# The last mixer tile goes ahead of all closing rows, with its unread state left out and a third gate-row buffer

## What was changed

The order of the last steps changes, and some work is left out:

- `head` of tile 15 comes right after `turn` of tile 14, ahead of the last expert's `gu`; before, it came after the unit with `gu` 22, `dn` 21 and after `tail` of tile 12.
- All closing rows come after `sum` of tile 15. Group 1 is split in halves between VectorE and GpSimd and comes last of all; group 0 stays with VectorE, group 2 with GpSimd. Gate rows are loaded in the order 0, 2, 3, 1, and tiles 12 to 14 are stored at once.
- In the last tile of each sequence (7 and 15) the product for the new state, its factors, its scaled sources and the addition to `S` are left out (`keeps`).
- Gate rows have three buffers instead of two (`FY_RING`), with three rows of zeros and three spare rows of DRAM for unused slots.
- On GpSimd, the last scatter and the old state's decay for tile 14 come after the first level of tile 15's sources, and tile 15's own-token products come after all its levels.
- In `mid` of tile 15 VectorE does all four scalings ahead of the additions. For tile 14 the sum of squares is made by four small matmuls instead of a VectorE reduction.

```diff
+FY_RING = 3
+SQ_BY_PE = TILES - 2
+SCALE_ORDER = [0, 2, 1]
+FIN_PARTS = [("DVE", 0, 0, GT), ("DVE", 1, 0, 2), ("POOL", 1, 2, GT), ("POOL", 2, 0, GT)]
 TAIL_STEPS = {("tail", LAST - 1): [("rn", 0, 0), ("bring", 0, 0), ("bring", 1, 0)],
               ("head", LAST + 2): [("bring", 2, 0), ("bring", 3, 0)],
+              ("turn", LAST + 2): [("head", LAST + 3, 0)],
               ("tail", LAST): [("bring", 4, 0), ("bring", 5, 0)],
-              ("head", LAST + 3): [("bring", 6, 0)],
-              ("tail", LAST + 1): [("rn", 1, 0), *(("scale", g, 0) for g in range(FIN)),
-                                   *(("load", g, 0) for g in range(FIN + 1))],
-              ("tail", LAST + 2): [("rn", 2, 0)],
-              ("norm", LAST + 2): [("fin", 0, 0)],
-              ("mid", LAST + 3): [("fin", FIN - 1, 0)],
-              ("sum", LAST + 3): [*(("fin", g, 0) for g in range(1, FIN - 1)), *(("last", LAST + c, 0) for c in range(FIN))],
-              ("tail", LAST + 3): [("rn", 3, 0), ("last", LAST + FIN, 0)]}
+              ("sum", LAST + 1): [("bring", 6, 0)],
+              ("tail", LAST + 1): [("load", g, 0) for g in (0, 2, 3, 1)],
+              ("norm", LAST + 2): [("scale", g, 0) for g in SCALE_ORDER],
+              ("tail", LAST + 2): [("rn", 1, 0), ("rn", 2, 0)],
+              ("sum", LAST + 3): [("fin", 0, 0), ("fin", 2, 0), *(("last", LAST + c, 0) for c in range(FIN))],
+              ("tail", LAST + 3): [("rn", 3, 0), ("last", LAST + FIN, 0), ("fin", 1, 0)]}
...
-        steps += [("head", t + 1, 0)] + [("pair", t + 1, 0)] * (u % 2)
+        steps += [("head", t + 1, 0)] * (t + 2 < TILES) + [("pair", t + 1, 0)] * (u % 2)
...
-        FY = [part(DM) for _ in range(2)]
+        FY = [part(DM) for _ in range(FY_RING)]
...
+        def keeps(t):
+
+            return t % TB < TB - 1
...
             def sources(t):
...
-                nc.gpsimd.tensor_tensor(
-                    out=E2[par][:, SUF, :], in0=E[:, SUF, par, :], in1=heads_of(DT, t), op=ALU.mult).then_inc(e2_ready, 1)
+                if keeps(t):
+                    nc.gpsimd.tensor_tensor(out=E2[par][:, SUF, :], in0=E[:, SUF, par, :], in1=heads_of(DT, t),
+                                            op=ALU.mult).then_inc(e2_ready, 1)
...
                     scaled(j)
                     if j == 0 and t == TILES - 1:
-                        own_tokens(t)
-                pool.wait_ge(e2_ready, 4 * t + 1)
-                scaled(SUF)
+                        scatter(NT - 1)
+                        old_state(t - 1)
+                if keeps(t):
+                    pool.wait_ge(e2_ready, slots_before(t) + 1)
+                    scaled(SUF)
...
                 if kind == "mid":
-                    u = t % TB
-
-                    if u > 0:
-                        pool.wait_ge(d_moved, d_of("mid", t - 1, news(t - 1)))
-                        nc.gpsimd.tensor_tensor(
-                            out=S1.rearrange("p (a h) -> p a h", a=HD), in0=S.rearrange("p (a h) -> p a h", a=HD),
-                            in1=ETOT[t // 2 % 2][:, par, :].unsqueeze(1).to_broadcast([P, HD, HEADS]),
-                            op=ALU.mult).then_inc(s1_ready, 1)
+                    if 0 < t % TB < TB - 1 and t + 2 < TILES:
+                        old_state(t)
                     if t + 1 < TILES:
                         sources(t + 1)
-                        if t + 1 < TILES - 1:
-                            own_tokens(t + 1)
+                        own_tokens(t + 1)
...
-                    if t > 1:
-                        dve.wait_ge(g_scattered[par], 16 * (t // 2))
-                    nc.vector.scalar_tensor_tensor(out=FY[par], in0=TZ, scalar=1.0, in1=OC,
+                    if t >= FY_RING:
+                        dve.wait_ge(g_scattered[t % FY_RING], 16 * (t // FY_RING))
+                    nc.vector.scalar_tensor_tensor(out=FY[t % FY_RING], in0=TZ, scalar=1.0, in1=OC,
```

More of the change, by code:

```diff
@@ L215, in schedule @@
         out.append((kind, t, i, a, d))
-        a, d = a + CHUNKS[kind][0], d + CHUNKS[kind][1] - (kind == "mid" and t % TB == 0)
+        a, d = a + CHUNKS[kind][0], d + CHUNKS[kind][1] - (kind == "mid" and t % TB in (0, TB - 1))
     return out, place, a, d
@@ L322, in mixer_moe_kernel @@
         O = [O_FLAT[:, i * DM:(i + 1) * DM] for i in range(GT)]
-        ZERO1 = O_FLAT[:, 0:XW]
+        UNUSED = [ZERO, *(O_FLAT[:, n * XW:(n + 1) * XW] for n in range(FY_RING - 1))]
         SPP = part(GT * HEADS)
@@ L396, in mixer_moe_kernel @@
         last_chain, last_made = sems("last_chain last_made")
-        fin_chain, fin_made = ([sem(f"fin_{n}{g}") for g in range(FIN)] for n in ("chain", "made"))
+        fin_chain = [sem(f"fin_chain{n}") for n in range(len(FIN_PARTS))]
+        fin_made = [sem(f"fin_made{g}") for g in range(FIN)]
         block = ctx.enter_context(nc.Block())
@@ L501, in _ @@
             sp.wait_ge(zero_made, 1)
[L502 to L504 removed]
+            for slot, unused in enumerate(UNUSED):
+                n = (NT + FY_RING - 1 - slot) // FY_RING
+                sp.dma_start(xs_tiles[:, slot::FY_RING, :],
+                             unused.unsqueeze(1).to_broadcast([P, n, XW])).then_inc(slots_zeroed, 16)
             def sort_rows(t):
@@ L570, in sp_step @@
                     if t == 0:
-                        for par in range(2):
-                            sp.wait_ge(g_scattered[par], 16 * ((NT + 1 - par) // 2))
+                        for slot in range(FY_RING):
+                            sp.wait_ge(g_scattered[slot], 16 * ((NT + FY_RING - 1 - slot) // FY_RING))
                     g = t
@@ L576, in sp_step @@
                 if kind == "last" and t == LAST:
[L577 to L581, removed]
+                    store_fin(0)
+                    store_fin(2)
+                if kind == "last" and t == LAST + FIN - 1:
+                    store_last(LAST, LAST + FIN)
+                if kind == "last" and t == TILES - 1:
+                    store_last(TILES - 1, TILES)
+                if kind == "fin" and t == 1:
+                    store_fin(1)
             for s in STEPS[FIRST:]:
                 sp_step(*s)
-            store_last(TILES - 1)
-            sp.wait_ge(z_stored, 16 * (FIN + GT))
+            sp.wait_ge(z_stored, 16 * (FIN + 2))
         @block.gpsimd
         def _(pool):
[L592 to L597, removed]
+            for slot, unused in enumerate(UNUSED):
+                nc.gpsimd.memset(unused[:, 0:DM], 0.0)
+                nc.gpsimd.memset(unused[:, DM:DM + 1], float(TOK + slot))
+                ins = nc.gpsimd.memset(unused[:, DM + 1:XW], 0.0)
+            ins.then_inc(zero_made, 1)
             nc.gpsimd.memset(MHALF[:, :], -0.5)
@@ L615, in _ @@
             pool.wait_ge(routed, 1)
[L616 removed]
+            pool.wait_ge(slots_zeroed, 16 * FY_RING)
             pool.wait_ge(xn_ready, GROUPS)
@@ L692, in carry, with scatter @@
                         nc.gpsimd.tensor_tensor(out=CARRY[:, :, 0:n], in0=CARRY[:, :, 0:n], in1=to, op=ALU.add).then_inc(carry_chain, 1)
+            def scatter(k):
+                pool.wait_ge(token_kept, k + 1)
+                pool.wait_ge(fy_made, k + 1)
+                pool.indirect_dma_start(
+                    out=g_dram, out_offset=bass.IndirectOffsetOnAxis(ap=TOKENS[:, k:k + 1], axis=0),
+                    in_=FY[k % FY_RING], in_offset=None).then_inc(g_scattered[k % FY_RING], 16)
             def pool_step(kind, t, i, a, d):
@@ L702, in pool_step @@
                     carry(t // GT + 2)
[L703 to L715, removed]
+                if kind == "fy" and t < NT - 1:
+                    scatter(t)
+                if kind == "fin":
+                    for n, (engine, g, lo, hi) in enumerate(FIN_PARTS):
+                        if engine == "POOL" and g == t:
+                            pool.wait_ge(o_scaled, SCALE_ORDER.index(g) + 1)
+                            pool.wait_ge(g_back[g], 16)
+                            pool.wait_ge(x_back[g], 16)
+                            zx, zo, zg = ZX[g][:, lo:hi, :], ZO[g][:, lo:hi, :], ZG[g][:, lo:hi, :]
+                            nc.gpsimd.tensor_tensor(out=zg, in0=zo, in1=zg, op=ALU.mult).then_inc(fin_chain[n], 1)
+                            pool.wait_ge(fin_chain[n], 1)
+                            nc.gpsimd.tensor_tensor(out=zx, in0=zx, in1=zg, op=ALU.add).then_inc(fin_made[g], 1)
                 if kind == "rn":
@@ L1271, in extra @@
                                 rates(2 * later + t % GT // 2)
-                    scale(0)
-                    extra(0)
+                    final = t == TILES - 1
+                    if final:
+                        for c in range(OFF + 1):
+                            scale(c)
+                    else:
+                        scale(0)
+                        extra(0)
                     add(1)
-                    scale(1)
+                    if not final:
+                        scale(1)
                     add(2)
@@ L1279, in dve_step @@
```

(15 more changed lines are left out.)

76 lines of the change are left out of this document (48 added, 28 removed).

## The computation

```python
xn = layernorm(x)
# mixer
gate, xBC, dt = split(xn @ in_proj_w.T)            # 512, 768, 64 columns
xs, B, C = split(silu(causal_conv4(xBC)))          # 512, 128, 128 columns
dt = softplus(dt + dt_bias)
y = ssd(xs * dt, -exp(A_log) * dt, B, C) + D * xs  # linear recurrence over a sequence
hg = y * silu(gate)
s = (hg * rsqrt(mean(hg * hg) + eps) * norm_w) @ out_proj_w.T
# experts: the one with the largest sigmoid(xn @ router_w), times that value p
g = silu(p * ((silu(xn @ gate_w[e]) * (xn @ up_w[e])) @ down_w[e]))
out = x + s * g
```

## Baseline

| | kernel before |
|---|---|
| median of 3 runs | 450.09 us (449.55 to 450.25) |
| the profiled execution's own time | 448.01 us |
| its span in the profile | 446.2 us |
| TensorE busy | 380.4 us (85%) |
| VectorE busy | 306.1 us (69%) |
| GpSimd busy | 227.1 us (51%) |
| ScalarE busy | 191.1 us (43%) |
| closing group 2 on GpSimd (L713, L715) | 2.35 and 2.00 us |

### One profiled run, no edit

One profiled execution on the slowest core, in us unless ns is written; L12 is line 12 of the kernel. 1 busy time (PEld: TensorE's weight loads), 2 busy tenths in 40 slices (PEclk: granted clock), 3 DMA queues, 4 the chain that ended last, 5 costly groups with the idle time before them and its releaser, 6 DMA issues. The chain is left out here.

```text
span 446.2 us, 7146 instructions
## 1 busy us (share of the span) xinstructions
PE 380.4 (85%) x2296; PEld 312.1 (70%) x2296; DVE 306.1 (69%) x616; ACT 191.1 (43%) x474; POOL 227.1 (51%) x284
## 2 busy tenths in 40 slices
PE   0885965774999999988999999998999999999453
PEld 0653643634878797957788968877788899999442
DVE  5736956766849385969757467879764667584696
ACT  1335865162272634363363553453455332533511
POOL 3200178875354190744655561907382655937980
PEclk9999889785999999999999999999999999999786
DMA  8960025582344756734664545754675656967934
GB/s 280 309 154 0 13 107 177 165 302 76 109 142 145 240 182 210 252 107 165 200 192 173 183 176 182 224 154 150 219 230 204 193 201 196 317 194 260 255 119 142
DMA packets 56469, 81.40 MB, mean 182 GB/s; under 512 B 5136, under 2 KB 34832, under 8 KB 56304
## 3 DMA queue, kind: packets, MB, share of 16 engines
q1 hardware_dynamic: 54560, 75.82, 53.8%
q0 software_dynamic: 1872, 5.13, 3.1%
HBM read 64.37 MB, written 16.56 MB: 181 GB/s over the span
## 5 line engine op out<-in xcount | busy, mean ns | idle before, releaser
L1064 PEld LDWEIGHTS BANK<-ARENA 128*128 128x128 f32 x736 | 87.7, 197 | 19.3 <-ACT ARENA L900 7.1
L1064 PE MATMUL BANK<-ARENA 128*128 128x128 f32 x736 | 89.0, 281 | 12.5 <-ACT ARENA L900 6.8
L633 POOL TENSOR_TENSOR ARENA<-ARENA 128x512 f32<-128x512 f32 x64 | 83.0, 1308 | 3.8
L1197 DVE SCALAR_TENSOR_TENSOR ARENA<-BANK,CONVC,ARENA 128x511 f32<-128x511 f32 (+2 forms) x72 | 53.7, 748 | 38.5 <-ACT ARENA L749 21.4
L706 POOL DMA_INDIRECT gate_rows<-ARENA x23 | 22.8, 989 | 108.4 <-DVE ARENA L1313 60.4
L966 PE MATMUL BANK<-ARENA,W_MAIN 128*128 128x512 f32 x160 | 74.7, 613 | 0.0
L1018 PE MATMUL BANK<-ARENA 128*128 128x128 f32 x384 | 50.1, 289 | 10.5 <-POOL ARENA L633 9.9
L1018 PEld LDWEIGHTS BANK<-ARENA 128*128 128x128 f32 x384 | 48.7, 203 | 12.8 <-issue 9.1
L966 PEld LDWEIGHTS BANK<-ARENA,W_MAIN 128*128 128x128 f32 x160 | 31.0, 200 | 34.9 <-issue 34.9
L1119 DVE TENSOR_TENSOR ARENA<-ARENA,BANK 128x256 f32<-128x256 f32 (+1 forms) x110 | 49.4, 449 | 6.8 <-POOL ARENA L674 2.9
L1119 DVE TENSOR_TENSOR BANK<-BANK,ARENA 128x512 f32<-128x512 f32 x62 | 42.9, 693 | 3.8 <-ACT ARENA L913 3.8
(11 more groups left out here) (126 smaller groups left out, 621.1 us busy)
## 6 DMA issues: line engine op xcount, KB each, us to landing
ARENA<-source_rows SPq DMA_DIRECT2D x96, 144.0 KB, 3.3
ARENA<-in_w_gate SPq DMA_DIRECT2D x23, 512.0 KB, 3.9
ARENA<-in_w_up SPq DMA_DIRECT2D x23, 512.0 KB, 4.8
ARENA<-in_w_down SPq DMA_DIRECT2D x23, 512.0 KB, 5.8
source_rows<-ARENA SPq DMA_DIRECT2D x16, 288.0 KB, 3.9
ARENA<-in_x SPq DMA_DIRECT2D x8, 512.0 KB, 6.1
ARENA<-x_by_expert SPq DMA_DIRECT2D x23, 129.0 KB, 5.5
ARENA<-gate_rows SPq DMA_DIRECT2D x4, 512.0 KB, 8.7
```

The lines of the kernel that those rows point to most:

```text
L633: nc.gpsimd.tensor_tensor(out=rows, in0=E2[par][:, slot, :].unsqueeze(1).to_broadcast([P, HD, HEADS]), in1=rows, op=ALU.mult).then_inc(x_s ...
L1064: ins = nc.tensor.matmul(bank[:, f * P:(f + 1) * P], lhsT=WEXP[:, slot, at:at + P], rhs=FXT[par][:, j, :], start=(j == 0), stop=(j == DK - 1))
L1197: ins = nc.vector.scalar_tensor_tensor(out=acc[:, off:], in0=bank[:, 0:GW - off], scalar=CONVC[:, blk, j:j + 1], in1=acc[:, off:], op0=ALU ...
```

## Expected

The prediction took the end to be bound by a chain through tile 15, not an engine. The tile 8.7 us earlier, less 2.8 us given back, nets 5.9 us: 444.2 us, between 441.0 and 447.8.

## Timing with the edit

Change in run time: -0.58%.

Over 20 runs of each the changed kernel takes 447.40 us (median; 445.18 us is its fastest) and the kernel before 450.14 us; the ratio is 0.9942, with a 95% interval of 0.9919 to 0.9965. Ratios leave out runs that count as slow, here 452.30 and 478.07 us of the changed kernel, while the medians and numbers of runs include them. So the change is worth 2.6 us (0.0058 of 450.14), or 1.6 to 3.6 us. Forecast were 5.9 us.

What follows compares the result with a forecast made beforehand.

Steps and rivals of the forecast that it cites:

- First term, the tile: At the kernel's end: tile 15 ends at 426.5 us, 8.7 us earlier, with GpSimd's last level done near 418.3 us.
- The third buffer of gate rows: On GpSimd ahead of the last scatter of gate rows: removes 2.25 us lost because VectorE sat on a two-buffer ring.
- Own-token products behind the levels: On GpSimd in tile 15: products no longer run ahead of its second level, bringing the last level 2.9 us earlier.
- The early head: Ahead of tile 15: should keep the sorted source rows from becoming the next wait; no size of its own given.
- VectorE's closing rows ahead of the tile: On VectorE ahead of tile 15: 3.41 us of closing rows removed from there and put behind the tile.
- Second term, the closing rows: Behind tile 15: 2.8 us given back for GpSimd's group 2 pair and half of group 1, about 1.4 us on VectorE.
- The rival, late gate rows: Behind tile 15, from the experiments: gate rows load late, at 424.62 us, and closing rows wait for them; no chance given.
- The strongest way to slower: Early head's transfers delay ScalarE's last experts and collide; closing rows end the kernel at about 452 us; chance of slower 0.07.

## Looking back

### Why the prediction had the mechanism and missed the size

The forecast was 444.2 us, 5.9 us less than before, by two terms: tile 15's gate product 8.7 us earlier, and 2.8 us given back since closing rows now run behind it. The measured gain is 2.6 us by the ratio of 0.9942 (0.9919 to 0.9965); the medians of 20 runs each are 447.40 and 450.14 us.

**The main cause of the outcome.** The closing rows put behind the last tile (`x + s * g` of the earlier tiles) run on VectorE and GpSimd at once, and the two engines take turns instead of working side by side: with GpSimd's share left out, VectorE's same rows were 4.2 us shorter. From the end of tile 15's gate product to the end of the kernel the changed kernel takes 16.6 us where the old one takes 11.0. That gives back 5.6 of the 8.0 us that the tile gained, in a first pair of traces, and 6.2 of 8.5 in a second; 2.4 and 2.3 us are left.

**First term, the tile: right in size, in part by luck.** Measured are 8.0 and 8.5 us against 8.7. The prediction had GpSimd's last level 5.4 us earlier and VectorE free of 3.41 us of closing rows. The last level that anyone reads ended 34.7 us behind the store of tile 11's mixer rows where it had ended at about 38.8: 4.1 us earlier. And in the kernel before it was not this level that set the tile's end: VectorE had waited for closing group 0's operands until 423.93 us and then worked without a pause to the end of the tile at 435.20, its closing rows first. Out of that run of work the change also took the sum of squares of tile 14, which the prediction did not count (timeline of VectorE before):

```profile
427.26 1.06 DVE L1308 TENSOR_REDUCE ARENA<-ARENA 128x128 f32<-128x512 f32 x1
```

Its steps were tested by undoing each alone, in one trace each.
- The third buffer of gate rows. With two again, VectorE waited 7.26 us ahead of the last expert's rows, and the tile came 2.7 us later.
- Own-token products behind the levels. In front of them again, the tile came 5.0 us later; 2.9 us had been counted.
- The early head, said only to keep the sorted rows from becoming the next wait. At its old place it made GpSimd wait 4.23 us for them, and the tile came 5.1 us later.
- VectorE's closing rows ahead of the tile. Put back, they held VectorE up for 6.33 us, since gate rows now come later than before, and the tile came 8.5 us later.

Each of the four, undone alone, brought the stretch from the store of tile 11's mixer rows to the end to between 61.1 and 61.7 us, with 58.9 and 58.0 in the changed kernel and 61.2 and 60.3 before. In each the trace shows the wait. How much each costs is less sure: in a kernel whose only edits concern closing rows and their norm factors, the trace had the tile 3.8 us later as well, behind a wait of 2.42 us for sorted rows, with 59.5 us for the stretch. Only the closing rows' 8.5 us stand well clear of that. What the four do suggest is that the parts do not add up: one of them missing can leave a wait that uses up the gain. Left unmeasured by themselves are the sum of squares on TensorE, the four scalings ahead of the additions and the state work dropped from tile 7.

The prediction did not mention what the new order needs as well: TensorE's clock. Before, TensorE stood idle 3.84 us and then ran the tile's products at a granted clock of 0.50, 16 of them in 3.76 us; VectorE, busy with closing rows, did not wait for them. In the changed kernel no idle time there is longer than 1.41 us, the clock stays at 1.00, and 8 take 1.13 us. With the own-token products in front again the clock fell to 0.50, and VectorE waited 1.01 and 0.80 us for the last two sets of products.

**Second term, the closing rows: mis-sized, and this is the step that failed.** The prediction took 2.8 us: 1.4 for VectorE's half group, the rest for GpSimd's pair ahead of the last norm factor. That treats the two engines as free of each other. The half group took its 1.4 us, but the norm factor held up nothing: it was done at 437.66 us, and its row on VectorE began at 441.64, behind rows without a pause. What the prediction put at nothing is that either engine holds up the other. With GpSimd's share left out, and VectorE's work unchanged, VectorE's pair for one group fell from 4.76 to 2.48 us, an addition from 1.50 to 0.43 us, a product from 1.31 to 0.48 us, and the whole stretch from 16.6 to 12.7 us. So 3.9 of the 5.6 us are standstill; 1.7 us are the work moved there. With all closing rows on VectorE the stretch took 15.8 us, no longer than with GpSimd's help. The Trainium skill has the rule on its page "SBUF — State Buffer", section "SBUF: two separate sides": a VectorE instruction with two SBUF inputs and a GpSimd instruction that reads SBUF use one shared port pair, which is an exclusive lock for the whole instruction, and the other one waits. The traces agree: instructions of VectorE with two inputs in SBUF took 1.50 instead of 0.43 us beside GpSimd, and 7 additions with one input in PSUM took 3.83 us beside GpSimd's pair and 3.84 us without it.

The trace of before had the sign. The prediction took 3.41 us from VectorE's pair ahead of the tile without asking why the same pair takes 2.48 us behind it, in this row of VectorE's timeline before:

```profile
436.85 2.48 DVE L1119 TENSOR_TENSOR ARENA<-ARENA 128x1024 f32<-128x1024 f32 x2
```

The first stood beside GpSimd's scaling of sources, the second beside an idle GpSimd. And the old order ran GpSimd's pair for group 2 beside additions from PSUM, where it cost VectorE nothing; the change moved it beside work on SBUF alone.

**The rival, late gate rows: not the main cause.** The last scatter of gate rows took 7.4 us to land where 3.73 us were needed before, behind 1.5 MB of mixer rows, so that gate rows were loaded 36.1 us behind the store of tile 11's mixer rows and not 31.8. But with GpSimd's closing rows left out they came no earlier (36.8 us), and the 3.9 us went all the same. What the lateness does set is how early GpSimd's closing rows can run. Two kernels gave GpSimd group 2 ahead of tile 14's norm factors, the second with 1 MB of mixer rows moved so that gate rows were loaded 2.3 us sooner: the stretch behind the tile took 13.5 us in both, but tile 15 came 3.8 and 2.8 us later, behind waits of 2.42 and 2.62 us for sorted rows. Nothing shows that these edits made the waits, as the first had changed nothing ahead of them; the ratios over 10 and 12 runs, 0.9943 and 0.9938, are that of the changed kernel.

**The strongest way to slower** was named as early transfers that hold up the tile. It did not occur in the changed kernel, but it is real: with 1 MB of mixer rows issued ahead of the early head the kernel took 451.95 us, 1.0048 of before.

### What to carry to other kernels

Before two engines are given shares of the same elementwise work, see whether both read only SBUF: put GpSimd's share beside VectorE's work on PSUM, or leave all of it to VectorE, which cost no more here. When the same instruction shows two durations in one trace (3.41 and 2.48 us here), find out why before using either in a sum. And an order of steps that cuts several waits should be judged by undoing each, in more than one trace: here every one of four, undone alone, was followed by a wait and a later tile, but the tile also moved by up to 5 us with no edit ahead of it.

### What the runs showed of the hardware that was not expected

- VectorE and GpSimd on SBUF alone: 4.76 us against 2.48 for a pair of 128x1024; with one operand in PSUM no difference (3.83 and 3.84 us for 7 additions).
- TensorE's granted clock fell from 1.00 to 0.50 in the last tile where it had stood idle for 3.84 or 3.91 us, and stayed at 1.00 where the idle times were 1.41 and 0.95 us. With two gate-row buffers it fell behind idle times of 1.61 and 0.66 us already: 16 products then took 3.67 us. With the closing rows at their old places it was 0.98 behind 1.51 us and 0.50 behind 0.94 us more.
- A scatter of one tile's gate rows landed after 3.73 us in one order and 7.4 us in another, behind loads of 1.5 MB that SyncE had issued just before; in two kernels that issued 1 MB of these earlier it was 3.7 and 3.6 us.
- The traces fall into two groups some 4 us apart by TensorE's granted clock from 40 to 60 us (0.91, or 0.66 to 0.74), in kernels with the same instructions up to there. Two single profiles can differ by that alone: here the changed kernel's span is the longer one, though it is the faster kernel.
